# Pair products of two chunks in one GpSimd instruction

## The edit

A full-chunk product handles two chunks that lie side by side in z: one instruction of 128 x 1024 with x_here read twice, after the transfers of both have landed. A group has two of them instead of four, in steps 0 and 2. The far product moves from step 2 to step 1. TensorE waits for the pair that a chunk belongs to.

```diff
             def product(g, i):
-                par, k = g % 2, SPLIT[i]
+
+                par, pair = g % 2, z[:, g % 2, 2 * i:2 * i + 2, :]
+                here = x_here[:, par, :]
                 if i == 0:
                     pool.wait_ge(x_here_in[par], landed(g))
-                pool.wait_ge(x_there_in[par][k], landed(g))
-                pool.tensor_tensor(chunk(par, k), x_here[:, par, :], chunk(par, k), ALU.mult).then_inc(z_ready, 1)
+                for k in SPLIT[2 * i:2 * i + 2]:
+                    pool.wait_ge(x_there_in[par][k], landed(g))
+                pool.tensor_tensor(pair, bass.AP(here.tensor, here.offset, [here.ap[0], [0, 2], [1, COLS]]), pair, ALU.mult)\
+                    .then_inc(z_ready, 1)
...
                     if g == 0 and c == 0:
-                        for i in range(FULL):
-                            if i == SPLIT.index(CHUNKS - 1):
-                                far_product(1)
-                            product(1, i)
+                        product(1, 0)
+                        far_product(1)
+                        product(1, 1)
                     if 2 <= g + 2 < GROUPS:
-                        product(g + 2, c)
-                        if c == 2:
+                        if c % 2 == 0:
+                            product(g + 2, c // 2)
+                        if c == 1:
                             far_product(g + 2)
...
-                        pe.wait_ge(z_ready, (g - 1) * FULL + i + 1)
+                        pe.wait_ge(z_ready, (g - 1) * FULL // 2 + i // 2 + 1)
```

## The computation

```python
e = jnp.stack([tbl_0[ids[:, 0]], ..., tbl_31[ids[:, 31]]], axis=1)    # (1024, 32, 32)
x0 = prev = e
for W in filters:                                                    # 32*32 -> 128, then 32*128 -> 128
    z = jnp.einsum('bhd,bmd->bhmd', x0, prev)
    b, h, m, d = z.shape
    z = z.reshape(b, h * m, d)
    cur = jnp.einsum('bpd,pn->bnd', z, W[0])
    cur = jax.nn.relu(cur)
    prev = cur
    outs.append(cur)
z = jnp.sum(jnp.concatenate(outs, axis=1), axis=-1)                  # (1024, 256)
h = jnp.concatenate([z, dense_ctx], axis=1)
h = jnp.maximum(h @ W_top1 + b_top1, 0.0)
h = jnp.maximum(h @ W_top2 + b_top2, 0.0)
y = h @ W_top3
```

## Baseline

| what | value |
|---|---|
| time, median of 3 (lowest, highest) | 1772.38 us (1771.2, 1772.6) |
| the profiled execution's own time | 1772.17 us |
| its span | 1770.4 us |
| TensorE matmul, busy | 1703.8 us (96%) |
| VectorE, busy | 1547.5 us (87%) |
| ScalarE, busy | 1481.2 us (84%) |
| GpSimd, busy | 1365.0 us (77%), 1091 instructions |
| DMA | 113.18 MB, mean 64 GB/s |

### Its profile

One profiled execution on the slowest core, in us unless ns is written; L12 is line 12 of the kernel. 1 busy time (PEld: TensorE's weight loads), 2 busy tenths in 40 slices (PEclk: granted clock), 3 DMA queues, 4 the chain that ended last, 5 costly groups with the idle time before them and its releaser, 6 DMA issues.

```text
span 1770.4 us, 27152 instructions
## 1 busy us (share of the span) xinstructions
PE 1703.8 (96%) x6935; PEld 1286.5 (73%) x6935; DVE 1547.5 (87%) x4024; ACT 1481.2 (84%) x5364; POOL 1365.0 (77%) x1091
## 2 busy tenths in 40 slices
PE   0799999999999999999999999999999999999998
PEld 0577777777777777777777777777777777777776
DVE  2488898998999899998989989899898889989895
ACT  2588888888888888888988898888888888888885
POOL 7499967988688976889679886898768998666650
PEclk9999999999999999999999999999999999999999
DMA  4222211221121221122112211212212221211100
GB/s 102 75 72 63 65 72 60 64 76 60 60 75 61 63 72 67 59 71 73 57 66 76 61 62 72 67 59 73 69 60 66 75 58 64 73 59 59 71 1 1
DMA packets 78480, 113.18 MB, mean 64 GB/s; under 512 B 8802, under 2 KB 30626, under 8 KB 78323
## 3 DMA queue, kind: packets, MB, share of 16 engines
q1 hardware_dynamic: 70131, 107.23, 17.0%
q0 software_dynamic: 8192, 4.21, 2.3%
HBM read 103.16 MB, written 8.26 MB: 63 GB/s over the span
## 4 chain that ended last, share of the span: by engine, by line
PE 72%; DVE 11%; ACT 6%; issue 6%; POOL 5%; DMA 0%; DVEq 0%; POOLq 0%; ACTq 0%
PE g_ps L737 20%; PE g_ps L738 20%; PE g_ps L739 20%; PE c_ps L722 10%; DVE run L567 7%; DVE run L575 4%; ACT scaled L437 3%; ACT g_ps L446 2%; POOL emb L330 2%; POOL z L351 1%; POOL scaled L344 1%; PE c_ps L715 1%; POOL z_far L356 0%; ACT xe L408 0%; POOL scaled L338 0%
## 5 line engine op out<-in xcount | busy, mean ns | idle before, releaser
L737 PE MATMUL g_ps<-w_hi,p_hi 128*128 128x512 f32 x2048 | 915.3, 447 | 12.9 <-DVE run L575 8.4
L437 ACT ACTIVATE scaled<-g_ps,emb 128x128 f32<-128x128 f32 x3072 | 886.6, 416 | 47.5 <-PE g_ps L739 44.4
L739 PE MATMUL g_ps<-w_hi,p_lo 128*128 128x512 f32 x2048 | 802.6, 392 | 0.0
L738 PE MATMUL g_ps<-w_lo,p_hi 128*128 128x512 f32 x2048 | 801.9, 392 | 0.0
L446 ACT ACTIVATE g_ps<-g_ps,emb 128x128 f32<-128x128 f32 x2048 | 590.4, 386 | 166.4 <-PE g_ps L739 166.1
L567 DVE SCALAR_TENSOR_TENSOR run<-g_ps,emb,run 128x128 f32<-128x128 f32 x2048 | 575.9, 343 | 56.0 <-PE g_ps L739 19.3
L737 PEld LDWEIGHTS g_ps<-w_hi,p_hi 128*128 128x128 f32 x2048 | 385.0, 188 | 179.4 <-issue 57.5
L344 POOL TENSOR_TENSOR scaled<-scaled 128x512 f32<-128x512 f32 x256 | 342.3, 1337 | 203.2 <-ACT scaled L437 185.1
L738 PEld LDWEIGHTS g_ps<-w_lo,p_hi 128*128 128x128 f32 x2048 | 385.5, 188 | 129.3 <-issue 60.8
L739 PEld LDWEIGHTS g_ps<-w_hi,p_lo 128*128 128x128 f32 x2048 | 384.5, 188 | 84.2
L575 DVE TENSOR_TENSOR run<-g_ps,run 128x512 f32<-128x512 f32 x512 | 352.4, 688 | 102.5 <-ACT g_ps L446 80.5
(11 more groups left out here) (107 smaller groups left out, 435.7 us busy)
## 6 DMA issues: line engine op xcount, KB each, us to landing
z<-x_rows SPq DMA_DIRECT2D x252, 256.0 KB
x_here<-x_rows SPq DMA_DIRECT2D x63, 256.0 KB
z_far<-x_rows SPq DMA_DIRECT2D x63, 192.0 KB
x_rows<-xt SPq DMA_DIRECT2D x126, 64.0 KB
emb<-tbl,ids_sb POOLq DMA_INDIRECT x256
z<-W_top SPq DMA_DIRECT2D x2, 512.0 KB, 5.5
z<-w_a SPq DMA_DIRECT2D x1, 256.0 KB, 2.5
z<-w_b SPq DMA_DIRECT2D x1, 192.0 KB, 2.6
```

Of the source, the lines that this page charges most:

```text
L437: last = act.activation(scaled[:, step % SCALED_BUFS, (at * HPB + j) * N2:(at * HPB + j + 1) * N2], ring(step, slot)[:, j * N2:(j + 1) * N ...
L737: pe.matmul(to, hi, w_hi, start=True, stop=False)
L738: pe.matmul(to, hi, w_lo, start=False, stop=False)
L739: pe.matmul(to, lo, w_hi, start=False, stop=True).then_inc(ready, 1)
```

## A guess before measuring

The prediction took TensorE to bound the kernel in steady state. It summed 1772.4 us + 3 for the start - 2 for the far product = 1773.4 us, 8 times in 10 between 1768.0 and 1778.5.

## On the chip

Slower: a run takes 2.9% more time than it did.

The changed kernel takes 1823.38 us (median of 4, 1819.48 to 1829.33) against 1772.49 us before: a ratio of 1.029, 95% interval 1.0257 to 1.0322, so slower by about 51 us. The profiled execution took 1820.95 us, its span is 1819.2 us against 1770.4 us.

What follows compares the result with a forecast made beforehand.

Steps and rivals of the forecast that it cites:

- TensorE bounds the steady state and the products do not touch it: Mid-run, TensorE was busy 169.32 of 170 us; over the whole run it waited for a product once, 3.5 us.
- the forecast of no change: Whole kernel: 1773.4 us predicted against 1772.4 us before; chance of staying within 0.2% was 0.54.
- A product of 1024 columns takes about 2.5 us: GpSimd's merged product: estimated at about 2.5 us, against 1.24 us for each product of 512 columns.
- whatever it saves is time GpSimd has to spare: GpSimd: any time saved by the merged product was counted as spare GpSimd time, with no size given.
- Only two places can move the end: Whole run: only ScalarE's copy of the far product (2 us returned) and the run's start (3 us lost) matter.
- the start: Run's beginning: TensorE waits 1.2 us more, group 2's second chunk lands 2.6 us later; together 3 us lost.
- The earlier far product returns 2 us: ScalarE's copy: most of its 15.3 us waiting for GpSimd goes, of which 2 us counts.
- GpSimd's wait for the second chunk falls into idle time: Later in the run: the added transfer wait is absorbed by GpSimd's 185.1 us of waiting before the second add.
- The strongest way to the other side: Start delay passed on whole, 1.2 + 3.8 us, far product returning nothing: 1777.4 us; slower had chance 0.27.

## Review

### Why the prediction was wrong

**Main cause.** The product of 1024 columns lasts 2.4 us where one of 512 lasted 1.25 us, and a VectorE instruction with both operands in SBUF stands still until the GpSimd instruction that is running has ended. The product also starts later, because it waits for a second transfer, and so falls on VectorE's first join (a sum of 1024 columns that it makes once a group): 49 of 64 joins met it, against 7 before, and the mean join went from 1439 to 2178 ns. The second join, 512 columns, met it 24 times, against 2. The two joins together took 60.6 us more, VectorE's other operations with two SBUF operands 20.9 us more. TensorE's weight loads waited 91.8 us instead of 40.6 us for VectorE to free a bank, and a group took 26.76 us instead of 26.03 us. Issuing each pair as two instructions of 512 columns, with the same step and the same waits, brought the kernel from 1823.4 to 1786.6 us: 37 of the 50 us are the price of the long instruction. VectorE was then busy for 54.8 us less.

**What remains.** The other 13 us did not come back with the shorter instructions. Products of 512 columns that wait for the second transfer too, with the far product left where it was, also took 1786.7 us; there ScalarE waited 52.6 us for a late far product instead of 15.3. With each pair as two instructions and the far product moved, TensorE waited 19.6 us for late products instead of 3.5. The move of the far product alone cost 7 us; VectorE's low part of the far chunk and its running sum, which met no product in the changed kernel and took 20.9 us more there, took 22.3 us more with this move alone. So that part of VectorE's loss probably belongs to the move and not to the long product, which was not tested. How these parts add up in the changed kernel stays open; 13 and 7 us don't simply add.

Point by point:

- *TensorE bounds the steady state and the products do not touch it.* This step failed, and with it the forecast of no change. TensorE was indeed busy 169.3 of 170 us, but its banks are freed by VectorE, and VectorE had little left. The only contact with GpSimd that was weighed was the semaphore: waits for a product, 3.5 us. The other is the length of GpSimd's instructions, and the kernel before already showed it: the mean join took 1439 ns where undisturbed ones took 1.21 us, and an operation of 512 columns 1113 ns on average where the same shape with a PSUM operand took 688.
- *A product of 1024 columns takes about 2.5 us, and whatever it saves is time GpSimd has to spare.* The duration was sized well (2.35 to 2.40 us undisturbed). That it is free was wrong: the time GpSimd holds in one piece is charged to VectorE.
- *Only two places can move the end, the far product and the start.* The places were too few. The start was sized well: 3 us forecast, 2.4 us measured at the first join. TensorE's wait for the first product grew by 1.1 us (1.2 forecast), and the first pair of group 2 began 3.4 us after the single product had (2.6 forecast, from 100 GB/s; from 72 to 80 us the queues of the kernel before moved 86 GB/s).
- *The earlier far product returns 2 us.* ScalarE's wait of 15.3 us went, as said, but the move alone made the kernel 7 us slower.
- *Later, GpSimd's wait for the second chunk falls into idle time.* GpSimd waited 99.0 us for transfers instead of 11.5 us, and its wait for ScalarE ahead of the second add fell from 185.1 to 112.4 us, so much of it was idle time exchanged. But the wait moved the product onto the join, and with 512-column products the wait alone cost 13 us.
- *The strongest way to the other side was 1777.4 us,* the delay at the start passed on whole. It named a real cost of the wrong size; the cost per group was not considered: over the 63 groups between the first and the last first join it came to 46.3 us, 0.735 us each.

### What to carry to other kernels

Before you merge two GpSimd instructions into one, list VectorE's instructions that read both operands from SBUF and compare their mean with their shortest duration: the surplus is what they stand behind GpSimd, and here it grew with the length of each GpSimd instruction: the first join lost 17.8, 31.2 and 62.0 us in all with pieces of 256, 512 and 1024 columns. Where VectorE is near the bottleneck, keep GpSimd's pieces short, but not so short that GpSimd becomes late: two pieces a pair beat both one and four here, and the four separate products of the kernel before, one in each step, beat them all (1773 us). Several waits ahead of one instruction also move its start, so ask what else runs at that time. Moving the instruction that is hit is no safe way out: with the first join two slots earlier the second join was hit harder, and only 12 us of the 50 came back.

### What the runs showed of the hardware

A GpSimd instruction that has been held up by VectorE shows the wait inside its own duration (an add of 1.3 us took 2.26 us), and so does VectorE's. Neither appears as idle time or as a wait; only the mean against the shortest shows it. Between two GpSimd instructions back to back a waiting VectorE instruction gets its turn: with the pair issued as two, the first join lost 22.9 us in 47 meetings, about 0.49 us each (under 0.1 us in 17 of them, in most of which it came first or between the two halves), instead of 59.4 us in 49, about 1.21 us each. And splitting has a price: pieces of 256 columns took 854 ns on average, against 1551 ns for 512 columns in the same place, so four of them, 3.4 us, are 10% longer than two, 3.1 us (waits behind VectorE included). Undisturbed, four in a row took 2.8 us, two of 512 took 2.5 us and one of 1024 took 2.35 to 2.40 us.
